# Two buffers for the stored block of values in the projection stage of a one-core attention and expert kernel

## The chip, the core and the metric

The kernel runs on one core of a Trainium2 chip. The metric is the device time of one execution in microseconds (us). PE is the matrix engine, DVE the vector engine, ACT the scalar engine, POOL the GpSimd engine and SP the engine that issues most transfers here. Each engine runs its own list of instructions in order, and engines wait for one another through semaphores.

## What is computed

The reference is one transformer layer on 2 sequences of 2048 tokens with 256 features: attention with 16 heads of 16 features and a relative position bias, then a layer norm, then one shared and eight routed feed-forward experts and a second layer norm. The part that this case is about comes first:

```
q = shape(hidden_states @ Wq + bq)
k = shape(hidden_states @ Wk + bk)
v = shape(hidden_states @ Wv + bv)
scores = jnp.einsum('bhqd,bhkd->bhqk', q * scale, k)
...
attn = jax.nn.softmax(scores.astype(jnp.float32), axis=-1).astype(scores.dtype)
ctx_out = jnp.einsum('bhqk,bhkd->bhqd', attn, v)
```

## The kernel before

**Projection.** The 4096 tokens are taken in 8 blocks of 512 (`NBLK`, index t). For each block PE transposes x (`turn_x`, L1340), multiplies it with the query and key weights (`project`, L1352, 24 products), transposes the next block's x, multiplies this block with the value weights (L1365, 24 products) and sums squares for the row norms (L1374). Every float32 operand is split into a high and a low part, so a product takes three matmuls. ACT moves the sums of q and k out of PSUM (L828 to L834) and makes the high part of the next x (L822). POOL squares q and k (L676, L678). DVE makes the other parts in one fixed order for each block (`project`, L981 to L999): `q_hi`, the low part of the next x, `k_hi`, `q_lo`, `k_lo`, the block of values `v_blk` (L993), then three steps on the norms (L997 to L999), the last of which lets PE transpose the x after the next.

**Stores.** Each block's four q and k parts and its values are stored to scratch tensors in memory by SP (`store_qkv`, L459 to L468), 512 KB each, from where every head later loads its own rows. The q and k parts have two buffers each, chosen by t % 2, and DVE waits for the store of block t - 2 before it writes `q_hi` (L981). `v_blk` has one buffer: DVE waits at L992 for the store of block t - 1 before it writes the block of values t.

**What SP does next, in program order.** Blocks 0 to 4 in a loop, each after a load of x for block t + 4; `store_bound(0)` (the softmax shifts of the first sequence, 4 transfers, L522 and L523); block 5; the loads of head 0 and sequence 0 (`load_qk`, L428 to L430, `load_v`, L435); block 6; the shift rows of these loads (L499); block 7; `store_bound(1)`; waits for all stores (L538 to L540); the loads of head 0 and sequence 1; the shift rows of these; two large fills of scratch memory with zeros (L575); then, for each later head, its loads, gated by attention sums that are done (`av_done`). A sequence's loads of one head are called its stack here.

**Attention.** PE makes scores (L1427), DVE adds the position bias to some of them (L1088), ACT takes exponentials (L866), PE multiplies with the values (L1443): 64 pairs of score blocks for each head, 32 for each sequence, 16 heads. PE goes through scores and sums in one fixed order and runs four pairs ahead of the exponentials. Before the first scores, DVE computes from the norms of all eight blocks whether a bound holds (`loose`, L1025), and PE, ACT, DVE and SP read it.

**Memory.** `k_hi0` and `k_lo0`, the buffers of the even blocks' k parts, lie in the pool `s_proj`, whose place the probabilities `probs` take over in attention. The other buffers, `x_blk2` and `x_blk3` among them, lie behind it in `s_late`.

The wait and the write that the change touches, in `project` of DVE:

```
dve.wait_ge(v_psum, t + 1)
dve.wait_ge(v_stored, (t + 1) * 16)
tt(v_blk[:, :, :], p_v.rearrange("p a (j c) -> p (a j) c", c=EMBD),
```

Of the kernel before, what the change touches and what calls it, by code (L numbers as in the profile page):

```python
# [30 lines left out]
FP32R = mybir.dt.float32r  # L31
# [6 lines left out]
P = 128  # L38
BATCH, SEQ, EMBD = 2, 2048, 256
# [8 lines left out]
CB = EMBD // P  # L48
BLK = 512
NBLK = TOKENS // BLK  # L50
JB = BLK // P
# [21 lines left out]
X_BUFS = 4  # L73
# [68 lines left out]
def build_program(nc, x_in, wq_in, bq_in, wk_in, bk_in, wv_in, bv_in, wo_in, bo_in, rel_in,  # L142
# [3 lines left out]
    sem = lambda name: ctx.enter_context(nc.semaphore(name))  # L146
# [7 lines left out]
    v_d = scratch("v_d", (TOKENS, EMBD), FP32)  # L154
# [16 lines left out]
    with ctx:  # L171
        def pool_of(stack):
            return lambda name, shape, dt=FP32: stack.enter_context(nc.sbuf_tensor(name, shape, dt))
# [32 lines left out]
        sb = pool_of(s_w)  # L206
# [3 lines left out]
        qk_parts = {n: [sb(f"{n}0", [P, CB, BLK], FP32R)] for n in ("q_hi", "q_lo")}  # L210
# [4 lines left out]
        sb = pool_of(s_bias)  # L215
# [6 lines left out]
        sb = pool_of(s_proj)  # L222
# [6 lines left out]
        bv_row = sb("bv_row", [P, EMBD])  # L229
        norm_ones = sb("norm_ones", [P, VCOLS], BF16)  # L230
        x_blk = [sb(f"x_blk{i}", [P, JB, EMBD]) for i in range(2)]
        qk_parts.update({n: [sb(f"{n}0", [P, CB, BLK], FP32R)] for n in ("k_hi", "k_lo")})
        squares = sb("squares", [P, 2, CB, BLK], BF16)
        q32, k32 = (sb(n, [P, CB, BLK]) for n in ("q32", "k32"))
        key_part, query_part = sb("key_part", [64, NBLK]), sb("query_part", [64, NBLK])
# [4 lines left out]
        sb = pool_of(s_attn)  # L240
# [8 lines left out]
        gen_hi = sb("gen_hi", [P, KC], FP32R)  # L249
        sb = pool_of(s_late)  # L250

        for n, parts in qk_parts.items():
            parts.append(sb(f"{n}1", [P, CB, BLK], FP32R))
        q_hi, q_lo, k_hi, k_lo = qk_parts.values()
        v_blk = sb("v_blk", [P, JB, EMBD])
        base = sb("base", [64, BATCH, EMBD], FP32R)
        x_blk += [sb(f"x_blk{i}", [P, JB, EMBD]) for i in range(2, X_BUFS)]
        s_late.close()
        s_attn.close()
        s_bias.close()  # L260
        sb = pool_of(s_ffn)
# [70 lines left out]
        norms_out = sem("norms_out")  # L332
# [3 lines left out]
        q_split, k_split = sem("q_split"), sem("k_split")  # L336
        squares_ready = sem("squares_ready")
        norm_psum = sem("norm_psum")
        qk_stored, v_stored = [sem(f"qk_stored{i}") for i in range(2)], sem("v_stored")
        gap_ready, gap_turned, loose_ready = sem("gap_ready"), sem("gap_turned"), sem("loose_ready")  # L340
        gen_loaded = [sem(f"gen_loaded{b}") for b in range(BATCH)]
        gen_scores, gen_added, gen_reduced = sem("gen_scores"), sem("gen_added"), sem("gen_reduced")
# [10 lines left out]
        acc_evac = sem("acc_evac")  # L353
        ctx_psum = sem("ctx_psum")
        ctx_normed = sem("ctx_normed")
        ctx_staged, x_res_loaded, x_res_ready = sem("ctx_staged"), sem("x_res_loaded"), sem("x_res_ready")
        a_in, a_out = sem("a_in"), sem("a_out")
        x1_ready, x1_kept = sem("x1_ready"), sem("x1_kept")
# [6 lines left out]
        f_xt_psum, f_xt_hi, f_xt_lo = sem("f_xt_psum"), sem("f_xt_hi"), sem("f_xt_lo")  # L365
# [15 lines left out]
        QK_STORES = 4  # L381
# [3 lines left out]
        p_xt, p_q, p_k, p_v = psum[:, 0:2, :], psum[:, 2:4, :], psum[:, 4:6, :], psum[:, 6:8, :]  # L385
# [34 lines left out]
        def load_qk(engine, h, b, loaded):  # L420
            keys = slice(b * SEQ, (b + 1) * SEQ)
            rows = bass.ds(h * HEAD_DIM, HEAD_DIM)
            for g in range(GROUPS):
                queries = slice(b * SEQ + g * Q_COLS, b * SEQ + (g + 1) * Q_COLS)
                r0 = g * GROUP
                both, high, far = slice(r0, r0 + 2 * HEAD_DIM), slice(r0 + 2 * HEAD_DIM, r0 + 3 * HEAD_DIM), slice(r0 + FAR_ROW, r0 + GROUP)
                for stack, src, cols, high_part in ((q_stack[b], q_d, queries, 1), (k_stack[b], k_d, keys, 0)):
                    engine.dma_start(stack[both, :].bitcast(FP32), src[rows, :, cols].rearrange("d a n -> (d a) n")).then_inc(loaded, 16)  # L428
                    engine.dma_start(stack[high, :].bitcast(FP32), src[rows, high_part, cols]).then_inc(loaded, 16)
                engine.dma_start(k_stack[b][far, :].bitcast(FP32),  # L430
                                 bass.AP(tensor=far_d.tensor, offset=h * (2 * FAR_LINE),
                                         ap=[[FAR_BLK, FAR_STEPS], [FAR_LINE, 2], [1, SEQ]])).then_inc(loaded, 16)
# [19 lines left out]
        def _(sp):  # L452
# [6 lines left out]
            def store_qkv(t, par):  # L459
                cols = bass.ds(t * BLK, BLK)  # L460
                sp.wait_ge(q_split, t + 2)
                for dst, src in ((q_d[:, 1], q_hi), (q_d[:, 0], q_lo)):
                    sp.dma_start(dst[:, cols].rearrange("(c p) n -> p c n", p=P), src[par][:, :, :].bitcast(FP32)).then_inc(qk_stored[par], 16)
                sp.wait_ge(k_split, t + 2)
                for dst, src in ((k_d[:, 0], k_hi), (k_d[:, 1], k_lo)):
                    sp.dma_start(dst[:, cols].rearrange("(c p) n -> p c n", p=P), src[par][:, :, :].bitcast(FP32)).then_inc(qk_stored[par], 16)
                sp.wait_ge(v_evac, t + 2)
                sp.dma_start(v_d[bass.ds(t * BLK, BLK), :].rearrange("(j p) c -> p j c", p=P), v_blk[:, :, :]).then_inc(v_stored, 16)  # L468

            load_x(0)  # L470
            for dst, src, loaded in zip(raw_qkv, (wq_in, wk_in, wv_in), qkv_loaded):
# [18 lines left out]
            for t in range(QB + 1):  # L490
                if t + X_BUFS < NBLK:
                    load_x(t + X_BUFS)
                store_qkv(t, t % 2)
# [32 lines left out]

            store_bound(0)
            store_qkv(QB + 1, (QB + 1) % 2)
            sp.wait_ge(far_stored, 4 * 16)
            sp.wait_ge(stacks_cleared, 2 * GROUPS * BATCH)  # L530
            load_qk(sp, 0, 0, stack_loaded[0])
            load_v(sp, 0, 0)
            store_qkv(NBLK - 2, 0)
            sp.wait_ge(shift_stored, SHIFT_STORES // 2 * 16)
            load_shift(0, 0)
            store_qkv(NBLK - 1, 1)
            store_bound(1)
            for stored in qk_stored:  # L538
                sp.wait_ge(stored, (NBLK // 2 + 1) * QK_STORES * 16)
            sp.wait_ge(v_stored, (NBLK + 1) * 16)  # L540
            load_qk(sp, 0, 1, stack_loaded[1])
            load_v(sp, 0, 1)
            sp.sem_inc(stacks_requested, 1)
# [387 lines left out]
        def _(dve):  # L931
# [8 lines left out]
            tt, ts, copy = nc.vector.tensor_tensor, nc.vector.tensor_scalar, nc.vector.tensor_copy  # L940

            for s, n in ((gen_reduced, 1), (gen_stored, 2 * 16), (q_split, 1), (k_split, 1), (v_evac, 1),
                         (norms_out, 1), *((stored, QK_STORES * 16) for stored in qk_stored), (v_stored, 16), (acc_evac, 1), (ctx_normed, 1), (x1_kept, 1), (a_out, 1), (f_xt_lo, 1),
                         (f1_done, 1), (hidden_done, 2), (y_evac, 1), (y_stored, 16)):
                dve.sem_inc(s, n)

# [33 lines left out]
            def project(t, par, turn, evac_next):  # L980
                dve.wait_ge(qk_stored[par], turn * (QK_STORES * 16) + QK_STORES * 16)  # L981
                dve.wait_ge(q_evac, t + 2)
                copy(q_hi[par][:, :, :], q32[:, :, :]).then_inc(q_high, 1)
                evac_next()
                dve.wait_ge(k_evac, t + 2)
                copy(k_hi[par][:, :, :], k32[:, :, :]).then_inc(k_high, 1)
                dve.wait_ge(q_high, t + 1)
                tt(q_lo[par][:, :, :], q32[:, :, :], q_hi[par][:, :, :], ALU.subtract).then_inc(q_split, 1)
                dve.wait_ge(k_high, t + 1)
                tt(k_lo[par][:, :, :], k32[:, :, :], k_hi[par][:, :, :], ALU.subtract).then_inc(k_split, 1)  # L990
                dve.wait_ge(v_psum, t + 1)
                dve.wait_ge(v_stored, (t + 1) * 16)  # L992
                tt(v_blk[:, :, :], p_v.rearrange("p a (j c) -> p (a j) c", c=EMBD),  # L993
                   bv_row[:, :].unsqueeze(1).to_broadcast([P, JB, EMBD]), ALU.add).then_inc(v_evac, 1)

                dve.wait_ge(norm_psum, t + 2)
                ts(shift[:, bass.ds(t * BLK, BLK)], p_norms[0:64, :], -NORM_MARGIN, None, ALU.mult)  # L997
                nc.vector.tensor_reduce(query_part[:, bass.ds(t, 1)], p_norms[0:64, :], AX.X, ALU.max)
                nc.vector.tensor_reduce(key_part[:, bass.ds(t, 1)], p_norms[64:P, :], AX.X, ALU.max).then_inc(norms_out, 1)  # L999
# [327 lines left out]
        def _(pe):  # L1327
# [106 lines left out]
            def sums(h, c, waited):  # L1434
                b, kc = divmod(c, KC)
                needs = 2 * c + 1
                if needs > waited:
                    pe.wait_ge(exp_done, h * PAIRS + needs + 1 + CREDIT_EXP)
                if kc == 0:
                    pe.wait_ge(acc_evac, h * BATCH + b + 1)  # L1440
                for half in range(2):
                    for slot, (_, qb) in enumerate(UNIT_PAIRS[2 * kc + half][0]):
                        last = mm(p_acc[VCOLS * qb:VCOLS * (qb + 1), :], v_stack[b][:, kc, :], probs[:, c % RING * QB + 2 * half + slot, :],  # L1443
                                  start=kc == 0, stop=kc == KC - 1)
                last.then_inc(av_done, 1)
                return max(needs, waited)
# [185 lines left out]
```

## Time and profile before

| | us |
|---|---|
| median of 3 runs | 1931.62 |
| lowest and highest | 1930.80 and 1932.34 |
| the profiled execution | 1930.43 |
| its span (first to last instruction) | 1928.3 |
| PE busy in it | 1761.3 (91%) |
| ACT busy in it | 1175.6 (61%) |

The profiled execution's own time holds 2.13 us outside of its span and is 1.19 us under the median. The projection takes up the first 104 us of the span, and attention runs from about 125 us on. Busy shares over the whole span say little of the projection, so its engines are read row by row. All starts below are in us from the start of the span.

### The profile page before, as it was taken

To read this page: it belongs to the slowest core of one execution; us is meant where nothing else is said; L and a number is where in the kernel's file an instruction comes from. 1 tells how busy PE (TensorE), PEld (TensorE's weight loads), DVE (VectorE), ACT (ScalarE), POOL (GpSimd) and SP (SyncE) were. 2 spreads that over 40 slices of the span, in tenths; PEclk is the share of its full clock that TensorE was granted. 3 is DMA by queue.
4 is the path that set the end of the run, shared out by engine and by line. 5 is a ranking of instruction groups with operands and counts; after the bars stand their busy time and mean duration, and the time that the engine had idled before them with its cause. 6 is when DMAs were issued, how large, how long until landed. Compare 5 with 4: busy or idle time off the path is not lost.

```text
span 1928.3 us, 34263 instructions
## 1 busy us (share of the span) xinstructions
PE 1761.3 (91%) x11023; PEld 979.5 (51%) x11024; DVE 665.1 (34%) x1500; ACT 1175.6 (61%) x1444; POOL 431.8 (22%) x260
## 2 busy tenths in 40 slices
PE   6949999999999999999999999999987999999950
PEld 5822222222222222222222388888876787888840
DVE  5832222222222222222222344434462333333335
ACT  2339999999999999999999823332321222222210
POOL 5335000000000000000000051111157956465027
PEclk9979999999999999999999999999998999999985
DMA  7898433424334242342423020000004223122014
GB/s 193 294 204 254 63 57 40 65 32 65 52 45 64 33 65 48 49 63 34 65 45 64 12 77 12 11 11 11 11 15 147 88 87 135 50 91 88 28 46 144
DMA packets 136996, 142.41 MB, mean 74 GB/s; under 512 B 77024, under 2 KB 111456, under 8 KB 132960
## 3 DMA queue, kind: packets, MB, share of 16 engines
q1 hardware_dynamic: 123392, 102.20, 26.2%
q0 software_dynamic: 11248, 39.16, 6.2%
q10 hardware_dynamic: 2320, 0.57, 0.2%
q8 instruction: 22, 0.36, 0.1%
q14 instruction: 14, 0.11, 0.0%
HBM read 99.50 MB, written 42.40 MB: 74 GB/s over the span
## 4 chain that ended last, share of the span: by engine, by line
PE 79%; SPq 5%; POOL 4%; DMA 3%; DVE 3%; ACT 3%; issue 3%; ACTq 0%; DVEq 0%; POOLq 0%
PE psum L1443 23%; PE psum L1427 19%; PE psum L1530 18%; PE psum L1541 9%; PE psum L1550 3%; ACT probs L866 3%; POOL y_rows L793 2%; SPq L575 2%; DMA x_stage<-sorted_x_d 2%; POOL sorted_x_d L767 2%; PE psum L1352 1%; PE psum L1490 1%; PE psum L1456 1%; PE psum L1485 1%; PE psum L1365 1%
## 5 line engine op out<-in xcount | busy, mean ns | idle before, releaser
L866 ACT ACTIVATE probs<-psum 128x1024 f32<-128x1024 f32 x1024 | 946.4, 1108 | 59.4 <-DVE psum L1088 36.3
L1443 PE MATMUL psum<-probs,v_stack 128*32 128x512 f32 x4096 | 546.5, 606 | 0.5 <-ACT probs L866 0.5
L1427 PE MATMUL psum<-q_stack,k_stack 64*128 64x512 f32 x2048 | 458.7, 491 | 19.6 <-ACT probs L866 14.8
L1427 PEld LDWEIGHTS psum<-q_stack,k_stack 64*128 64x128 f32 x2048 | 186.8, 184 | 547.7 <-ACT probs L866 519.4
L1088 DVE TENSOR_TENSOR psum<-psum,band 128x256 f32<-128x256 f32 (+3 forms) x608 | 217.0, 359 | 651.0 <-PE psum L1427 635.1
L1530 PE MATMUL psum<-w_parts,xt_hi 128*128 (+1 forms) x1088 | 352.0, 405 | 9.4 <-issue 5.8
L891 ACT ACTIVATE hidden<-psum 128x512 f32<-128x512 f32 x136 | 81.3, 598 | 323.7 <-PE psum L1530 323.7
L1530 PEld LDWEIGHTS psum<-w_parts,xt_hi 128*128 128x128 f32 x1088 | 202.7, 190 | 61.5 <-issue 17.7
L1530 PE MATMUL psum<-w_parts,xt_lo 128*128 (+1 forms) x544 | 216.7, 398 | 0.0
L734 POOL TENSOR_TENSOR x_res<-x_res,bo_row 128x1024 f32<-128x1024 f32 x8 | 19.2, 2395 | 868.2 <-DMA x_res<-in_L_attn_hidden_states 868.2
L1541 PE MATMUL psum<-w_parts,ht_hi 128*128 (+1 forms) x1088 | 203.3, 288 | 6.8 <-issue 3.4
L1176 DVE TENSOR_TENSOR hidden<-hidden,psum 128x512 f32<-128x512 f32 x136 | 93.6, 688 | 290.9 <-ACT hidden L891 290.9
L895 ACT ACTIVATE ht_hi<-psum 128x512 fp32r<-128x512 f32 x136 | 74.3, 596 | 193.2 <-PE psum L1550 193.2
L1541 PEld LDWEIGHTS psum<-w_parts,ht_hi 128*128 128x128 f32 x1088 | 169.3, 190 | 10.0 <-issue 6.8
L1541 PE MATMUL psum<-w_parts,ht_lo 128*128 (+1 forms) x544 | 153.8, 283 | 0.0
L1443 PEld LDWEIGHTS psum<-probs,v_stack 128*32 128x32 f32 x4096 | 81.0, 108 | 135.2 <-issue 129.1
L695 POOL TENSOR_TENSOR w_parts<-w_raw,w_parts 128x2048 fp32r<-128x2048 f32 x27 | 124.2, 4601 | 2.1
L1530 PEld LDWEIGHTS psum<-w_parts,xt_lo 128*128 128x128 f32 x544 | 103.2, 190 | 24.3
L694 POOL TENSOR_TENSOR w_parts<-w_raw,one_col 128x2048 fp32r<-128x2048 f32 x27 | 97.2, 3602 | 45.4 <-DMA w_raw<-in_L_ffn_W 28.0
L1541 PEld LDWEIGHTS psum<-w_parts,ht_lo 128*128 128x128 f32 x544 | 103.5, 190 | 0.0
L1181 DVE TENSOR_TENSOR ht_lo<-psum,ht_hi 128x512 fp32r<-128x512 f32 x136 | 87.9, 686 | 44.2 <-ACT ht_hi L895 43.8
L1550 PE MATMUL psum<-ident,hidden 128*128 128x128 f32 x544 | 72.0, 275 | 2.6 <-DVE hidden L1176 2.6
(182 smaller groups left out, 1038.7 us busy)
## 6 DMA issues: line engine op xcount, KB each, us to landing
w_raw<-in_L_ffn_W POOLq DMA_DIRECT2D x24, 1024.0 KB, 7.8
k_stack<-k_d SPq DMA_DIRECT2D x64, 256.0 KB
q_stack<-q_d SPq DMA_DIRECT2D x64, 128.0 KB
k_stack<-k_d SPq DMA_DIRECT2D x64, 128.0 KB
k_stack<-far_d SPq DMA_DIRECT2D x64, 112.0 KB
sorted_x_d<-zeros SPq DMA_DIRECT2D x1, 5120.0 KB, 38.9
x_stage<-sorted_x_d SPq DMA_DIRECT2D x37, 128.0 KB, 2.0
sorted_y_d<-y_sb SPq DMA_DIRECT2D x36, 128.0 KB, 1.7
```

The lines of the kernel that those rows point to most:

```text
L694: step(nc.gpsimd.tensor_tensor(high, raw, one_col[:, :].to_broadcast([P, WCOLS]), ALU.mult))
L695: done = nc.gpsimd.tensor_tensor(w_parts[:, slot, 1, m, :], raw, high, ALU.subtract)
L866: nc.scalar.activation(probs[:, at:at + 2, :], score_buf[BUF[n]], ACT.Exp).then_inc(exp_done, 1)
L891: nc.scalar.activation(hidden[:, half, :], f_h(half, 0), ACT.Gelu).then_inc(gelu_done, 1)
L1088: tt(here, here, add, ALU.add).then_inc(band_added, 1)
L1176: tt(hidden[:, half, :], hidden[:, half, :], f_h(half, 1), ALU.mult).then_inc(hidden_done, 1)
L1181: tt(ht_lo[:, part, :].rearrange("p i k -> p (i k)"), f_ht[:, half, :], ht_hi[:, part, :].rearrange("p i k -> p (i k)"), ALU.subtract).the ...
L1427: last = mm(buf[:, slot, :], k_stack[par][group, kc * P:(kc + 1) * P], q_stack[par][group, at:at + BLK], start=True, stop=True)
L1443: last = mm(p_acc[VCOLS * qb:VCOLS * (qb + 1), :], v_stack[b][:, kc, :], probs[:, c % RING * QB + 2 * half + slot, :], start=kc == 0, stop ...
L1530: last = mm(f_h(half, m), (xt_hi, xt_lo)[xp][:, c, :], w_parts[:, slot, wp, m, at:at + HALF], start=k == 0, stop=k == 3 * CB - 1)
L1541: last = mm(f_y, (ht_hi, ht_lo)[hp][:, i, :], w_parts[:, slot, wp, 2, i * EMBD:(i + 1) * EMBD], start=k == 0, stop=k == 3 * IC - 1)
L1550: last = nc.tensor.transpose(f_ht[:, half, i * P:(i + 1) * P], hidden[:, half, i * P:(i + 1) * P], ident[:, :])
```

## The change

The block of values gets two buffers and two semaphores, chosen by t % 2 as for q and k. DVE waits for the store of block t - 2 before it writes the values of block t. SP's last wait on value stores becomes two. `k_hi0` and `k_lo0` move to the pool behind the probabilities, and `x_blk2` and `x_blk3` take their place. No instruction is added, removed or put at another place on any engine, except for SP's second wait and a second start value of a semaphore on DVE.

```diff
-        qk_parts.update({n: [sb(f"{n}0", [P, CB, BLK], FP32R)] for n in ("k_hi", "k_lo")})
+        x_blk += [sb(f"x_blk{i}", [P, JB, EMBD]) for i in range(2, X_BUFS)]
...
+        qk_parts.update({n: [sb(f"{n}0", [P, CB, BLK], FP32R)] for n in ("k_hi", "k_lo")})
...
-        v_blk = sb("v_blk", [P, JB, EMBD])
+        v_blk = [sb(f"v_blk{i}", [P, JB, EMBD]) for i in range(2)]
...
-        x_blk += [sb(f"x_blk{i}", [P, JB, EMBD]) for i in range(2, X_BUFS)]
...
-        qk_stored, v_stored = [sem(f"qk_stored{i}") for i in range(2)], sem("v_stored")
+        qk_stored, v_stored = ([sem(f"{n}_stored{i}") for i in range(2)] for n in ("qk", "v"))
...
-                sp.dma_start(v_d[bass.ds(t * BLK, BLK), :].rearrange("(j p) c -> p j c", p=P), v_blk[:, :, :]).then_inc(v_stored, 16)
+                sp.dma_start(v_d[bass.ds(t * BLK, BLK), :].rearrange("(j p) c -> p j c", p=P), v_blk[par][:, :, :]).then_inc(v_stored[par], 16)
...
-            sp.wait_ge(v_stored, (NBLK + 1) * 16)
+            for stored in v_stored:
+                sp.wait_ge(stored, (NBLK // 2 + 1) * 16)
...
-                dve.wait_ge(v_stored, (t + 1) * 16)
-                tt(v_blk[:, :, :], p_v.rearrange("p a (j c) -> p (a j) c", c=EMBD),
+                dve.wait_ge(v_stored[par], turn * 16 + 16)
+                tt(v_blk[par][:, :, :], p_v.rearrange("p a (j c) -> p (a j) c", c=EMBD),
```

In DVE's list of start values, `(v_stored, 16)` becomes one such entry for each of the two semaphores.

## Rows read from the trace of the kernel before

**Rows 1.** Waits, 0 to 160: engine, line, releaser; total us, times, longest.

```profile
DVE v_blk L993 <- DMA v_d<-v_blk: 17.9, 3, 10.0
```

**Rows 2.** Timeline of DVE: start, us, line, what, idle before and releaser.

```profile
46.13 1.23 DVE L993 TENSOR_TENSOR v_blk<-psum,bv_row 128x1024 f32<-128x1024 f32 x1 [7.16 <-DMA v_d<-v_blk]
...
79.99 1.58 DVE L983 CAST q_hi<-q 128x1024 fp32r<-128x1024 f32 x1
...
115.94 1.22 DVE L993 TENSOR_TENSOR v_blk<-psum,bv_row 128x1024 f32<-128x1024 f32 x1 [10.03 <-DMA v_d<-v_blk]
...
121.42 0.14 DVE L1025 TENSOR_SCALAR loose<-bound_gap 1x1 int32<-1x1 f32 x1
128.25 0.70 DVE L1088 TENSOR_TENSOR psum<-psum,band 128x256 f32<-128x256 f32 x2 [6.69 <-issue]
```

**Rows 3.** Timeline of PE, ACT and POOL around block 2, one later POOL row.

```profile
36.25 0.40 PE L1374 MATMUL psum<-squares,norm_ones 128*32 128x512 bf16 x4
49.30 1.97 PE L1340 MATMUL psum<-ident,x_blk 128*128 128x128 f32 x8 [6.95 <-DVE key_part L999]
...
43.05 0.68 ACT L834 ACTIVATE k<-psum,bk 128x512 f32<-128x512 f32 x1
...
43.81 1.89 POOL L678 TENSOR_TENSOR squares<-k 128x1024 bf16<-128x1024 f32 x1 [0.82 <-ACT k L834]
...
79.13 1.89 POOL L676 TENSOR_TENSOR squares<-q 128x1024 bf16<-128x1024 f32 x1 [5.16 <-ACT q L829]
```

**Rows 4.** Chain that ended last, blocks 2 to 4: start, us, what.

```profile
51.27 3.55 PE psum L1365 x24
...
55.15 5.70 PE psum L1352 x24
60.84 0.87 PE psum L1340 x8
61.72 2.87 PE psum L1365 x24
```

**Rows 5.** Timeline of SP's issues, and the time to landing of L468's stores.

```profile
80.35 1.44 SPq L522 DMA_DIRECT2D shift_d<-shift  x1
...
84.06 1.43 SPq L523 DMA_DIRECT2D shift_d<-base  x1
...
110.59 2.32 SPq L499 DMA_DIRECT2D q_stack<-shift_d  x2
...
115.21 1.17 SPq L466 DMA_DIRECT2D k_d<-k_lo  x1
...
133.04 3.84 SPq L499 DMA_DIRECT2D q_stack<-shift_d  x2
...
137.62 33.35 SPq L575 DMA_DIRECT2D sorted_y_d<-zeros  x1
...
DMA to landing us min/median/max: 5.3/6.4/7.1
```

**Rows 6.** Chain that ended last, from the projection's end to head 1.

```profile
123.21 0.03 SPq L540
...
180.95 7.26 DMA v_stack<-v_d
```

**Rows 7.** Timeline of PE in attention's head 0 and at head 1's first scores.

```profile
124.68 1.65 PE L1427 MATMUL psum<-q_stack,k_stack 64*128 64x512 f32 x6 [3.61 <-issue]
...
157.43 0.90 PE L1427 MATMUL psum<-q_stack,k_stack 64*128 64x512 f32 x4
...
188.25 0.49 PE L1427 MATMUL psum<-q_stack,k_stack 64*128 64x512 f32 x2 [0.19 <-DMA v_stack<-v_d]
```

**Rows 8.** Windows: us, busy us (count) by engine, granted clock, DMA share, GB/s.

```profile
124.00:134.00 10.00, 5.58 (x20) 2.17 (x22) 1.13 (x3) 4.69 (x5) 2.18 (x3) 0.50 0.92 147
134.00:150.00 16.00, 16.00 (x108) 4.33 (x104) 3.81 (x11) 15.35 (x17) 9.35 (x18) 0.98 1.10 168
...
200.00:260.00 60.00, 58.92 (x392) 17.35 (x390) 16.23 (x44) 58.53 (x65) 0.00 (x0) 1.00 0.34 51
```

More of the change, by code:

```diff
@@ L942, in _ @@
             for s, n in ((gen_reduced, 1), (gen_stored, 2 * 16), (q_split, 1), (k_split, 1), (v_evac, 1),
-                         (norms_out, 1), *((stored, QK_STORES * 16) for stored in qk_stored), (v_stored, 16), (acc_evac, 1), (ctx_normed, 1), (x1_kept, 1), (a_out, 1), (f_xt_lo, 1),
+                         (norms_out, 1), *((stored, QK_STORES * 16) for stored in qk_stored), *((stored, 16) for stored in v_stored), (acc_evac, 1), (ctx_normed, 1), (x1_kept, 1), (a_out, 1), (f_xt_lo, 1),
                          (f1_done, 1), (hidden_done, 2), (y_evac, 1), (y_stored, 16)):
```

## The prediction

> **What bounds the kernel now.** I read the waits of the first 160 us first. DVE's write of the values waited three times for the store of the block before, 17.9 us in all [rows 1]. The timeline of DVE places the two long ones: 7.16 us at block 1, until 46.13, and 10.03 us at block 7, until 115.94 [rows 2]; the third, what is left, is 0.7 us. Then I asked who stood still because of them. At block 1, PE: it idled 6.95 us before 49.30, released by DVE's last norm step, so it had been ready at 42.35 [rows 3]. Between the two, PE works without such gaps: a block is 5.70 + 0.87 + 2.87 us and the norm products [rows 4]. At block 7 PE has finished the projection, and what is late is the flag `loose`, written at 121.42 + 0.14 = 121.56, and behind it the first scores at 124.68 and the first bias add at 128.25 [rows 2, 7].
>
> Last I followed the chain that ended last past this point. It does not go through the first scores of attention. It leaves SP's wait for the stores at 123.21, goes through the loads of sequence 1 and the two zero fills, whose issue alone holds SP for 33.35 us from 137.62, and then the loads of head 1, whose last lands at 180.95 + 7.26 = 188.21 [rows 5, 6]. PE starts head 1's scores at 188.25 and had waited 0.19 us for that load [rows 7]. So two chains meet at 188.2, attention's head 0 and SP's transfers, with nothing to spare. From there on both PE (58.92 of 60 us) and ACT (58.53) are full [rows 8]. **The gain of the kernel is what the later of the two chains gains.**
>
> **Block 1's wait.** The new wait is for a block that does not exist (block -1), so it costs nothing. DVE is free at 46.13 - 7.16 = 38.97 and the value products are done before PE's norm products at 36.25 [rows 2, 3]; the write and three norm steps end 7.16 earlier and let PE transpose x of block 3 at 42.35, where it was ready: its stall of 6.95 is gone. What is late next is `q_hi` of block 2, which must wait for block 0's q and k stores. These are ahead, on the same queue, of the value store that landed at about 46.1 [rows 2], so by then they are down at the latest. The high part of x is not late: ACT is free for it at 43.05 + 0.68 = 43.73 [rows 3]. Until 43.81 + 1.89 = 45.70 POOL squares k [rows 3]. At block 5 `q_hi` ran into such a squaring: it took 1.58 us, from 79.99, and ended at 81.57, 0.55 after POOL's end at 79.13 + 1.89 = 81.02 [rows 2, 3]. The same here ends `q_hi` at 46.25 (46.8 if the store is as late as 46.1). The low part of x follows in 1.2 us, at 47.45, and PE goes on with its norm products (0.4 [rows 3]) to block 3's products at 47.8. They stood at 55.15 [rows 4]. **Projection from block 3 on: 7.35 us earlier.** Without the brake on `q_hi`, PE bounds: 42.35 + 0.87 + 2.87 + 0.4 = 46.5, 8.7 us earlier; with the late store 47.8 + 0.55, 6.8. I take 7.35, between 6.8 and 8.7. In the 7.35 is 1.8 us of clock: after the stall the transposes took 1.97 us and the value products 3.55, where the next block has 0.87 and 2.87 [rows 3, 4].
>
> The Trainium skill, SBUF — State Buffer, section "SBUF: two separate sides", says that VectorE and GpSimd share a port pair as an exclusive lock, so that the one that comes second waits for the other's whole instruction. By that rule `q_hi` waits until 45.70 and then runs whole, which is what block 5's row shows to within 0.1 us; without it the sum would be 0.7 us larger.
>
> Later blocks keep the pace. PE's period is 5.70 + 0.87 + 2.87 + 0.4, 9.8 us [rows 3, 4]; SP's five stores and one load, at 1.2 to 1.4 us each as its issues in [rows 5], are some 8, so the queue catches up, and the 0.7 us wait falls behind PE's own work.
>
> **Block 7's wait.** DVE's write comes 10.03 + 7.35 = 17.4 us earlier, at 98.6, as the new wait is for block 5, long stored. `loose` is then written at about 104.2. Attention needs stack 0 as well: its shift rows were issued at 110.59 to 112.91 [rows 5], and with 7.35 less and some 6 us of queue they land at about 109 to 110; DVE's 6.69 us before the first add [rows 2] start at 104.2 to 105.2 and end near 111.5. So the first bias add comes at about 111.5 to 112 against 128.25: 16.4 us earlier. Sequence 1 is first used at 157.83 (the second pair of the row at 157.43), 141.4 then; its last load was issued by 136.88 [rows 5, 7], 129.3 then. 12 us are enough.
>
> **SP's chain.** It does not gain 17. From block 4's stores to 116.4 SP issues one transfer after the other, so all of this moves by 7.35. Block 7's k store was issued at 115.21 to 116.38 [rows 5]; its value store would follow at 109.0, and lands 5.3 to 7.1 later, 116.1 at most. `store_bound(1)` no longer waits for DVE. Its four issues take 5.1 us in a full queue (the first sequence's, from 80.35 to 84.06 + 1.43 [rows 5]), so 110.3 + 5.1 = 115.4. SP leaves its waits at 115.4 to 116.1, where it was 123.21: 7.1 to 7.8 us earlier, I take 7.7. The rest of the chain, fills and loads, is 65.0 us long (188.21 - 123.21) with the same transfers beside it, POOL's among them, since they are gated by SP. I keep it, plus or minus 1 us. **Head 1's loads land at 180.5.**
>
> **Where the other 9 us go.** PE reaches head 1's scores at 188.0 - 16.4 = 171.6 and stands there until 180.5, 8.9 us, with ACT dry behind it. **The gain at this point is 7.7.** A price comes with it. In a gap of 6.95 us the granted clock fell to 1.2 GHz, and the first 3.4 us of work after it cost the 1.8 us above; from 124 to 134 the clock was 0.50, and 0.98 from 134 on [rows 8]. PE leads this stretch, so I charge 1.7; the bounds are 0 (ACT hides it) and 3.4 (twice as long).
>
> The layout of the buffers changes no instruction and costs nothing: `x_blk2` and `x_blk3` are read for the last time in block 7, before the probabilities are written.
>
> **Sum.** 7.7 - 1.7 = 6.0 us. From the profiled 1930.43 that gives 1924.4, and from the median, 1.19 higher, **1925.6 us**. From the bounds: at worst 6.6 - 1.0 - 3.4 = 2.2 us of gain, at best 8.7 + 1.0 = 9.7, so 1922 to 1929.5.
>
> **Rivals.**
> *All three waits come back.* If the fills' end moves with attention's start, 16.4 us are gained: 1915.2. The Trainium skill's Trainium Kernel Development and Optimization, "Best Practices", recommends double buffering for overlap of transfer and compute, and the plain reading of it would be this. Speaking for it, DVE alone loses 17.9 us; against it, SP's 33.35 us issue stands between, fed by SP's order and not by DVE [rows 5, 6]. 0.05.
> *The transfer takes the place of the wait.* If block 0's or 1's q and k stores hold `q_hi` for as long as the value store held the values, the projection gains nothing, only block 7's wait is gone, SP's chain gains at most the 0.5 us between the stores' landing and 123.21, and the new stall costs 1.7: 1932.8. For it: the value store is only one transfer behind on the same queue. Against: q_hi needed block 0's stores at 49.2 and would now need them at 45, when they are nearly down. 0.11.
> *Slower: the clock stays low after the new stall.* At half clock PE, full at 58.92 of 60 [rows 8], loses half a us in each. It has eaten the 7.7 after 15 us of attention and is 0.2% slower after 23; at 27 us it would be 13.5 - 7.7 = 5.8 slower, 1937.4. For it: the ten us from 124 on all ran low. Against: PE was busy in 5.58 of these only, and in the next 16, all busy, the mean is 0.98 [rows 8]. 0.04.
>
> **Chances.** The forecast has 0.80. 0.2% is 3.9 us, about what a measurement of this kernel can tell from no change; a gain under 3.9 us is within the forecast's bounds and takes 0.05 of it. So faster 0.75 + 0.05 = 0.80, same 0.05 + 0.11 = 0.16, slower 0.04. The range is the forecast's own, 1922.0 to 1929.5.
>
> **What would show it.** In the changed profile: no wait of `v_blk` for its store; block 3's products near 47.8 and `q_hi` of block 2 stretched; the first add near 112; SP leaving the stores' waits near 115.5 and the loads of head 1 landing near 180.5; PE with a gap of some 9 us before head 1's first scores and a low clock after it. It is wrong if that gap is missing, if the fills end at another distance from 123.21, or if `q_hi` of block 2 waits beyond 46.8.

## The result, and the profile after

| | before | changed |
|---|---|---|
| median of 12 runs each, taken side by side | 1933.86 us (1930.80 to 1937.83) | 1927.86 us (1924.45 to 1930.13) |
| ratio, 95% interval | | 0.9968 [0.9959, 0.9977] |
| profiled execution, its span | 1930.43, 1928.3 | 1929.21, 1927.5 |

The change gains 0.32%, 6.2 us by the ratio; 6.0 were forecast. The median before came out 2.2 us higher than the one first shown, so the absolute 1927.86 lies above the 1925.6 of the forecast, within its range.

The two profiled executions sit at opposite ends of their spreads: the one before was quicker than all 12 runs beside it, the one after is among the four longest of its 12. So their spans differ by 0.8 us only. I therefore use them for where time moved, not for how much, and took a second profile of both kernels.

The waits of the first 200 us, changed kernel (engine, line, releaser: total us, times, longest). No row of `v_blk` is left, where [rows 1] had 17.9 us:

```profile
PE psum L1428 <- DMA v_stack<-v_d: 11.6, 1, 11.6
...
PE psum L1428 <- DMA q_stack<-shift_d: 6.1, 1, 6.1
...
DVE q_hi L984 <- DMA k_d<-k_lo: 4.9, 1, 4.9
```

Three waits have come in its place: PE's for head 1's loads, PE's for the shift rows of the first stack, which now set attention's start, and DVE's for block 0's k store. The timeline of DVE (start, us, what, [idle before <- releaser]), against [rows 2]:

```profile
38.51 1.22 DVE L994 TENSOR_TENSOR v_blk<-psum,bv_row 128x1024 f32<-128x1024 f32 x1
...
46.56 0.69 DVE L984 CAST q_hi<-q 128x1024 fp32r<-128x1024 f32 x1 [4.94 <-DMA k_d<-k_lo]
...
101.18 1.23 DVE L994 TENSOR_TENSOR v_blk<-psum,bv_row 128x1024 f32<-128x1024 f32 x1
...
106.66 0.14 DVE L1026 TENSOR_SCALAR loose<-bound_gap 1x1 int32<-1x1 f32 x1
...
113.29 0.43 DVE L1089 TENSOR_TENSOR psum<-psum,band 128x256 f32<-128x256 f32 x1 [6.49 <-PE psum L1428]
```

Block 1's values are written at 38.51 and block 7's at 101.18, without a wait. But `q_hi` of block 2 now stands 4.94 us for block 0's k store. The first bias add comes 15.0 us earlier (113.29 against 128.25). The chain that ended last (start, us, what), against [rows 4, 6]:

```profile
49.27 6.80 PE psum L1353 x24
56.07 0.87 PE psum L1341 x8
56.95 2.87 PE psum L1366 x24
...
119.33 0.03 SPq L541
...
133.39 33.79 SPq L576
...
177.26 7.44 DMA v_stack<-v_d
```

SP leaves its waits at 119.33, 3.9 us earlier than the 123.21 of before; then come the same fills and loads, and head 1's last load lands at 184.70, only 3.5 earlier than 188.21. PE's timeline shows the same, against [rows 7]:

```profile
172.67 0.50 PE L1428 MATMUL psum<-q_stack,k_stack 64*128 64x512 f32 x2 [0.33 <-ACT probs L867]
...
184.75 0.80 PE L1428 MATMUL psum<-q_stack,k_stack 64*128 64x512 f32 x2 [11.58 <-DMA v_stack<-v_d]
```

PE is ready for head 1 some 12 us sooner than SP's loads, and stands for 11.58 us. What that does to the clock is in the windows (stretch, length, then busy us and count of PE, PEld, DVE, ACT, POOL; then granted clock, DMA share, GB/s):

```profile
46.00:49.00 3.00, 0.35 (x4) 0.14 (x4) 2.41 (x3) 0.00 (x0) 0.00 (x0) 0.86 1.03 341
49.00:56.10 7.10, 7.10 (x30) 5.58 (x27) 6.08 (x8) 1.27 (x2) 1.30 (x1) 0.82 1.05 377
172.70:184.70 12.00, 0.47 (x2) 0.15 (x2) 0.30 (x1) 1.86 (x2) 7.93 (x2) 0.57 0.70 132
184.70:190.00 5.30, 5.09 (x24) 1.33 (x24) 1.32 (x3) 2.85 (x3) 0.00 (x0) 0.68 0.00 0
...
190.00:1089.00 899.00, 882.12 (x5808) 261.81 (x5808) 244.17 (x663) 871.11 (x945) 3.63 (x3) 1.00 0.35 51
...
1089.00:1093.00 4.00, 3.92 (x18) 1.04 (x22) 1.90 (x6) 3.39 (x5) 0.00 (x0) 0.57 0.00 0
```

Behind the gap PE runs 5 us at a clock of 0.68, then at full clock for 899 us, and drops once more, to 0.57, in head 15. Before, the same stretch had

```profile
1089.00:1093.00 4.00, 2.50 (x16) 0.89 (x16) 1.55 (x6) 4.00 (x5) 0.90 (x1) 1.00 0.19 67
```

How much of the gain is left at the end of attention is read from ACT's last group of exponentials: before, then changed.

```profile
1103.97 3.04 ACT L866 ACTIVATE probs<-psum 128x1024 f32<-128x1024 f32 x3 [0.86 <-DVE psum L1088]
```

```profile
1103.41 3.05 ACT L867 ACTIVATE probs<-psum 128x1024 f32<-128x1024 f32 x3 [0.86 <-DVE psum L1089]
```

0.56 us in this pair. So of 15.0 us at the start of attention 11.5 went into the gap (3.5 were left at head 1), and 2.9 of those 3.5 were lost up to this point, where the rows show two spells of low clock.

### The profile page after: what moved, and what is told of

It reads as the page before. It is cut to its first block, busy times and chain, and to the rows that moved or that the text cites. A ratio compares the mean times of both kernels' runs of the same rounds, so it can differ in the third digit from the quotient of the medians.

```text
span 1927.5 us, 34265 instructions
## 1 busy us (share of the span) xinstructions
PE 1761.1 (91%) x11023; PEld 975.5 (51%) x11024; DVE 666.6 (35%) x1500; ACT 1176.0 (61%) x1444; POOL 432.0 (22%) x260
## 4 chain that ended last, share of the span: by engine, by line
PE 80%; SPq 4%; POOL 4%; DMA 4%; DVE 3%; ACT 3%; issue 3%; ACTq 0%; DVEq 0%; POOLq 0%
PE psum L1444 24%; PE psum L1428 19%; PE psum L1531 17%; PE psum L1542 9%; PE psum L1551 3%; ACT probs L867 2%; PE psum L1353 2%; POOL y_rows L794 2%; DMA x_stage<-sorted_x_d 2%; SPq L576 2%; POOL sorted_x_d L768 2%; PE psum L1491 1%; PE psum L1457 1%; PE psum L1486 1%; PE psum L1496 1%
```

## The experiments

The theory is the one of the forecast: attention's head 0 and SP's transfers meet at head 1, and the later of the two decides. Its rivals are that each wait removed counts by itself, or that something else (the moved buffers, the clock) makes the difference. All times are beside the kernel before on the same chip; its medians there were 1933.45, 1933.94 and 1934.57 us. "us by ratio" is the ratio minus 1, times that median.

| kernel | median, us | ratio [95%] | us by ratio |
|---|---|---|---|
| changed | 1927.86 | 0.9968 [0.9959, 0.9977] | -6.2 |
| layout_only | 1932.54 | 0.9994 [0.9983, 1.0004] | -1.2 |
| half_copies | 1937.72 | 1.0017 [1.0007, 1.0027] | +3.3 |
| block7_waits | 1925.86 | 0.9954 [0.9942, 0.9966] | -8.9 |
| block7_free | 1937.22 | 1.0016 [1.0006, 1.0027] | +3.1 |
| fills_late_one | 1932.15 | 0.9996 [0.9987, 1.0005] | -0.8 |
| fills_late_two | 1913.75 | 0.9895 [0.9879, 0.9910] | -20.3 |
| late_block7_waits | 1927.91 | 0.9959 [0.9945, 0.9972] | -7.9 |
| late_block7_free | 1923.18 | 0.9940 [0.9925, 0.9954] | -11.6 |

Several expectations missed. half_copies was expected 1 to 4 us under the changed kernel and came out 9.9 over it; one_again missed in where it put the spread. fills_late_two (19.7 us by the medians) and block7_waits (7.6) gained more than their 13 to 16 and 5 to 7; block7_free, late_block7_waits and late_block7_free came out 1.2, 1.9 and 0.2 us above their ranges.

**Second profiles of both kernels (two_again, one_again).** Nothing is edited.

> The changed kernel unaltered, a second profile. Its first profiled execution had 1929.21 us, its median is 1927.86. Theory: gaps and waits are the same, while the landing of the early stores moves by 1 to 2 us from execution to execution, and with it block 3's products (47 to 50) and the loads of head 1 (PE's gap before them 8 to 12 us).

> The kernel before unaltered, a second profile. Its first profiled execution had 1930.43 us, its median over all runs is 1933. Theory: the chain through SP decides, so that an execution that is slower by 1 to 4 us has head 1's first scores later than 188.25 by as much, behind the loads, with a gap of PE there; if instead head 1 starts at 188.25 again, the spread comes from a later stage.

The second execution of the changed kernel took 1926.61 us. DVE:

```profile
44.38 1.32 DVE L984 CAST q_hi<-q 128x1024 fp32r<-128x1024 f32 x1 [2.92 <-DMA k_d<-k_lo]
...
110.52 0.43 DVE L1089 TENSOR_TENSOR psum<-psum,band 128x256 f32<-128x256 f32 x1 [6.62 <-PE psum L1428]
```

its chain,

```profile
47.51 5.67 PE psum L1353 x24
...
57.28 5.67 PE psum L1353 x24
...
116.49 0.03 SPq L541
...
181.59 0.80 PE psum L1428 x2
```

Here block 0's last store is down 2 us sooner. `q_hi` waits 2.92, is stretched to 1.32 beside POOL and ends at 45.70, 0.54 after POOL's squaring. Block 3's products start at 47.51 and run at full clock, and block 4's at 57.28: 7.7 us earlier than the 64.95 of before, where the first profile had 60.18, 4.8 earlier. SP leaves at 116.49 and head 1 starts at 181.59, 6.7 earlier. Of this, 3.8 are left at the last exponentials (1100.15). So these two executions of one kernel differ by 2.6 us, and by 3.3 at the last exponentials, and on the way to it one 512 KB store landed at 44.3 or at 46.4 us. Two profiles of edited kernels below (block7_waits, late_block7_waits) had it late as well: `q_hi` at 46.52 and 46.67, block 4's products at 60.32 and 60.44. fills_late_two has the wait too (4.99 us, block 3's products in 6.84), but with all of it some 2.3 us earlier.

The rows also show where the 2 us come from. The store took 6.5 us to land in both executions, but SP issued it at 39.92 in the first and at 37.80 in the second, each 18.3 us behind its write of the bias line, at 21.59 and 19.45. That write waits for DVE's last step on the line, here in the first and in the second execution:

```profile
19.73 1.83 DVE L972 TENSOR_SCALAR bias_line<-bias_line,rel_t 16x192 f32<-16x192 f32 x1
```

```profile
19.11 0.31 DVE L972 TENSOR_SCALAR bias_line<-bias_line,rel_t 16x192 f32<-16x192 f32 x1
```

In the first this step stands beside POOL's squaring of block 0's k (19.52 to 21.45) and ends 0.11 us after it; in the second it is over before that squaring starts at 19.56. In both profiles before it took 0.31 us, and SP's write stood at 20.09 and 20.07. No wait or write that the change edits stands ahead of this step, so whether it meets the squaring looks like chance of the execution; that was not tested.

The second execution before took 1932.26 us, 1.8 more than the first. Its waits for `v_blk` were much the same, and its last exponentials came 0.8 us later. This was not SP's chain, which had been expected to decide: head 1's scores had no gap in front of them (188.41, with 0.34 us of waiting for ACT, not for a load), and attention itself had begun 0.8 us later (first bias add at 129.09). The other 1.0 us arose behind attention and I did not follow it: from the start of this last group to the end of the span the profiles of all kernels show 824.1 to 827.5 us, whatever had been changed ahead of it.

**The moved buffers alone (layout_only).** The kernel before with one buffer of values, `k_hi0` and `k_lo0` beside the projection's late buffers, and `x_blk2`, `x_blk3` in the memory of the probabilities:

```
-        qk_parts.update({n: [sb(f"{n}0", [P, CB, BLK], FP32R)] for n in ("k_hi", "k_lo")})
+        x_blk += [sb(f"x_blk{i}", [P, JB, EMBD]) for i in range(2, X_BUFS)]
...
+        qk_parts.update({n: [sb(f"{n}0", [P, CB, BLK], FP32R)] for n in ("k_hi", "k_lo")})
...
-        x_blk += [sb(f"x_blk{i}", [P, JB, EMBD]) for i in range(2, X_BUFS)]
```

> The kernel before with only the change of memory: the even blocks' k parts behind the probabilities, x_blk2 and x_blk3 in their old place, one buffer of values. Every theory so far: no measurable change (within 0.2% of before), since no instruction or wait differs. A gain or loss over 2 us would mean that the place of a buffer matters, and a part of the changed kernel's 6 us would be its.

0.9994, with 1 inside the interval. The layout does nothing that can be told from no change, though the interval would hold a gain of up to 3.3 us. In its profile the last exponentials start at 1104.86, where they did before (1103.97 and 1104.75), so what the changed kernel gains is put down to the second buffer.

**Block 0's store sooner (half_copies).** The changed kernel with half as many copies of the bias line in scratch memory, so that SP's write of 1152 KB ahead of block 0's stores becomes 576 KB. The loads of the bias bands, on POOL's and ACT's queues, become twice as many at half the size.

```
-    COPIES = 32
+    COPIES = 16
```

> The changed kernel with 16 instead of 32 copies of the bias lines in scratch memory: the bias store ahead of block 0's stores in SP's queue is halved (1152 to 576 KB), the loads of the bias tables are twice as many. Theory: in the changed kernel q_hi of block 2 waits 4.9 us for block 0's k store because that queue is full from the bias store on. Then block 0's stores land 4 to 7 us earlier here, q_hi of block 2 waits 0 to 1 us, block 3's products start 2 to 4 us earlier than 49.2 at the full clock, SP leaves its waits for the stores 2 to 4 us earlier than 119.33, and the time is 1 to 4 us under the changed kernel's, if the twelve more loads on ACT and POOL do not hold the first bias add. Rival: the queue is bound by the blocks' own stores; then the wait stays at some 5 us and the time at that of the changed kernel.

DVE:

```profile
41.93 1.62 DVE L984 CAST q_hi<-q 128x1024 fp32r<-128x1024 f32 x1
...
120.17 0.70 DVE L1089 TENSOR_TENSOR psum<-psum,band 128x256 f32<-128x256 f32 x2 [17.30 <-issue]
```

the chain in the projection,

```profile
46.47 5.70 PE psum L1353 x24
...
56.26 5.67 PE psum L1353 x24
```

and SP:

```profile
115.10 0.91 SPq L428 DMA_DIRECT2D q_stack<-q_d  x1
...
129.18 45.83 SPq L576 DMA_DIRECT2D sorted_y_d<-zeros  x1
```

In the projection this is what it was made for. The wait of `q_hi` is gone, and block 4's products start 8.7 us earlier than before, at full clock. `q_hi` takes 1.62 us next to POOL's squaring of q instead of 0.69, and PE never waits for it. SP is out of its waits by 115.10, 4.3 us sooner than the changed kernel's first profile (119.39 for the same load). Yet the kernel is 9.9 us slower than the changed one by the medians, and 7.6 at the last exponentials (1110.98). The issue of the second fill took 45.83 us instead of 33.79 beside twice as many band loads, and head 1's scores, which wait for `v_stack` as in the changed kernel, started at 192.43, 7.7 later than 184.75. A faster projection gains nothing where the fills hold SP for longer. That the added band loads are what lengthens the issue was not tried by itself. That the first bias add waited as well (17.30, for a band) costs nothing, as head 1 waits for SP longer.

**One wait of two (block7_waits, block7_free).** Each is the changed kernel with one of the two waits of before put back, the first at block 7, the second at all other blocks:

```
                 dve.wait_ge(v_stored[par], turn * 16 + 16)
+                if isinstance(t, int) and t == NBLK - 1:
+                    dve.wait_ge(v_stored[1 - par], turn * 16 + 32)
```

```
                 dve.wait_ge(v_stored[par], turn * 16 + 16)
+                if not (isinstance(t, int) and t == NBLK - 1):
+                    dve.wait_ge(v_stored[1 - par], turn * 16 + 16 * (1 + par))
```

> The changed kernel, but DVE's write of the values of block 7 waits for block 6's store again as before. Block 1's and block 6's waits stay away. Theory: SP's chain still gains what the projection gains (4 to 7 us), attention starts that much earlier instead of 15, the two chains meet again at head 1 with a gap of PE under 3 us, no low clock there; the time is that of the changed kernel or 1 to 2 us less, 5 to 7 under before. Rival: block 7's wait of 10 us is what brings the gain; then at most 2 us under before.

> The changed kernel, but for blocks 0 to 6 DVE's write of the values waits for the store of the block before again, so that only block 7's wait of 10 us is gone. Theory: SP's chain starts as late as before (SP leaves its waits for the stores at 122.7 to 123.2), attention starts some 9 us earlier, and PE has a gap of some 9 us before head 1 with a low clock behind it; the time is that of before to 2 us more (1931 to 1936). Rival: block 7's wait brings the gain; then 5 us or more under before.

block7_waits, DVE and PE (in the profile shown, block 0's store was late, as in the changed kernel's first profile):

```profile
111.46 1.23 DVE L996 TENSOR_TENSOR v_blk<-psum,bv_row 128x1024 f32<-128x1024 f32 x1 [10.16 <-DMA v_d<-v_blk]
...
124.15 0.70 DVE L1091 TENSOR_TENSOR psum<-psum,band 128x256 f32<-128x256 f32 x2 [7.07 <-issue]
```

```profile
183.47 0.74 PE L1430 MATMUL psum<-q_stack,k_stack 64*128 64x512 f32 x4 [0.33 <-ACT probs L867]
```

block7_free, DVE and PE:

```profile
105.22 1.23 DVE L996 TENSOR_TENSOR v_blk<-psum,bv_row 128x1024 f32<-128x1024 f32 x1
...
117.47 0.70 DVE L1091 TENSOR_TENSOR psum<-psum,band 128x256 f32<-128x256 f32 x2 [6.63 <-PE psum L1430]
```

```profile
188.44 0.80 PE L1430 MATMUL psum<-q_stack,k_stack 64*128 64x512 f32 x2 [11.24 <-DMA v_stack<-v_d]
```

With block 1's wait gone and block 7's back, attention starts only 4.1 us earlier than before, but SP's loads are just in time, PE has no gap at head 1, and the whole gain is there: 0.9954, and 4.0 us at the last exponentials of this profile (1099.97). With block 7's wait gone alone, attention starts 10.8 us earlier, and head 1 starts at 188.44, where it was (188.25); SP leaves its waits by 123.16, as before. All of it goes into the gap, and the kernel is slower than before, 3.1 us by ratio and 3.1 at the last exponentials (1107.08). **That is the price of the gap and its clock**, with SP's chain unmoved. Block 7's wait, 10 of the 17.9 us, was worth nothing with the fills where they are; removing it alone costs.

**The fills behind head 1's loads (fills_late_one, fills_late_two).** SP loads head 1 first and issues the zero fills then; the first on the kernel before, the second on the changed one.

```
-for lines in (sorted_x_d, sorted_y_d[SURE_TILES * P:, :]):
-    ...
-with sp.Fori(1, HEADS) as h:
+def load_head(h):
     ...
+load_head(1)
+for lines in (sorted_x_d, sorted_y_d[SURE_TILES * P:, :]):
+    ...
+with sp.Fori(2, HEADS) as h:
+    load_head(h)
```

> The kernel before with only the fills moved behind head 1's loads. Theory: in the kernel before the two chains meet at 188.2 with 0.19 us of waiting, so moving the fills alone gains 0 to 0.5 us (1931 to 1934, no measurable change), and the 13 to 16 us of the other kernel of this call need both edits. Rival: the fills slow attention down in any case; then this one gains some 8 to 10 us as well.

> The changed kernel with the two zero fills issued by SP after head 1's loads instead of before them. Theory: of the 15 us by which attention starts earlier, all but a few are lost because head 1's loads stand behind the fills on SP. Then this kernel has no 11.6 us gap of PE before head 1's first scores, attention keeps its earlier start, and the time is 13 to 16 us under the kernel before (about 1917). Rival: the lost microseconds go elsewhere (low clock, attention at another pace), the fills have nothing to do with it; then the time stays at some 1927, 6 under before.

fills_late_one on DVE and PE: attention starts, and head 1 follows, where they did before.

```profile
127.86 0.70 DVE L1092 TENSOR_TENSOR psum<-psum,band 128x256 f32<-128x256 f32 x2 [6.71 <-issue]
```

```profile
187.59 0.73 PE L1431 MATMUL psum<-q_stack,k_stack 64*128 64x512 f32 x4 [0.34 <-ACT probs L870]
```

fills_late_two on SP, PE and ACT, with ACT's first exponentials of the kernel before ahead of its own:

```profile
150.81 0.41 SPq L435 DMA_DIRECT2D v_stack<-v_d  x1
...
181.20 5.21 SPq L583 DMA_DIRECT2D sorted_x_d<-zeros  x1
186.45 10.98 SPq L583 DMA_DIRECT2D sorted_y_d<-zeros  x1
```

```profile
170.86 0.74 PE L1432 MATMUL psum<-q_stack,k_stack 64*128 64x512 f32 x4 [0.34 <-ACT probs L871]
```

```profile
128.88 4.69 ACT L866 ACTIVATE probs<-psum 128x1024 f32<-128x1024 f32 x5 [27.66 <-DVE psum L1088]
```

```profile
112.34 4.69 ACT L871 ACTIVATE probs<-psum 128x1024 f32<-128x1024 f32 x5 [18.10 <-DVE psum L1093]
...
1087.40 3.05 ACT L871 ACTIVATE probs<-psum 128x1024 f32<-128x1024 f32 x3 [0.86 <-DVE psum L1093]
```

Alone, moving the fills gives 0.8 us within an interval around zero, as attention's own chain ends at the same time. Together with the second buffer it gives 20.3 us, and the two edits alone give 6.2 and 0.8: each chain hid the other. Head 0's last and head 1's first scores now stand together, in the row at 170.86, without a gap. ACT's first exponentials are 16.5 us earlier than before (112.34 against 128.88) and its last 16.6: what was won at the start of attention is all there at its end. This is the best version, and faster than both kernels. The two profiled executions are 16.8 us apart, and behind attention they differ by 0.2 only (824.5 and 824.3). The rest up to 20.3 lies in the spread: the profiled execution before was 3.0 us under the median beside these runs.

**One wait of two again, with the fills late (late_block7_waits, late_block7_free).** The same two edits on fills_late_two.

> The kernel with two buffers and the fills behind head 1's loads (1913.75 us), with block 7's write of the values waiting for block 6's store again. With the fills in their old place this wait cost nothing (1925.86 against the changed kernel's 1927.86). Theory: with SP's fills out of the way attention's start is what counts, so the same wait now costs what it takes: attention starts 9 to 12 us later than 112.3 and the time is 1922 to 1926. Rival: the wait is hidden in any case; then 1912 to 1916.

> The same kernel (two buffers, fills behind head 1's loads) with the waits for the store of the block before put back for blocks 0 to 6, so that only block 7 is free. With the fills in their old place this was 3 us slower than before (1937.22). Theory: attention starts 5 to 8 us later than 112.3 with no gap of PE before head 1; the time is 1918 to 1923, 10 to 15 under before. Rival: freeing block 7 is bad for the kernel by itself; then no faster than before.

ACT in the one and in the other:

```profile
125.37 4.69 ACT L871 ACTIVATE probs<-psum 128x1024 f32<-128x1024 f32 x5 [28.64 <-DVE psum L1095]
...
1100.36 3.05 ACT L871 ACTIVATE probs<-psum 128x1024 f32<-128x1024 f32 x3 [0.86 <-DVE psum L1095]
```

```profile
120.21 4.69 ACT L871 ACTIVATE probs<-psum 128x1024 f32<-128x1024 f32 x5 [16.71 <-DVE psum L1095]
...
1095.89 3.04 ACT L871 ACTIVATE probs<-psum 128x1024 f32<-128x1024 f32 x3 [0.86 <-DVE psum L1095]
```

Now both waits count. Putting block 7's back costs 13.0 us at the start of attention and 13.0 at its end, 14.2 by the medians and 12.4 by the ratios; putting the others back costs 7.9, 8.5, 9.4 and 8.7. Some 2.5 us of what the profiles show is not the waits': SP wrote the bias line at 21.80 and 21.83 here and at 19.33 in fills_late_two, and block 4's products stand at 60.44 in late_block7_waits and at 57.91 there, ahead of any wait put back. What is left of the 13.0 is near the 11.01 us for which block 7's write waits. The same edit, freeing block 7, costs 3.1 us by ratio with the fills in front of head 1's loads (block7_free against before) and brings 12 to 14 with the fills behind. The changed kernel is 2.0 us slower than block7_waits too, but their two intervals overlap, so this difference alone shows nothing.

## Why the prediction came out

**Held.** *The gain of the kernel is what the later of the two chains gains*: the eight edited kernels that were timed all follow it. SP's chain from its waits to head 1 was forecast at 65.0 us and measured 184.75 - 119.33 = 65.4 and 181.59 - 116.49 = 65.1 (77.3 in half_copies, with its longer fill). The layout is free (layout_only). Freeing block 7 only feeds a gap of PE at head 1 (block7_free). The sum, 6.0, is close to the 6.2 measured, though not by its terms.

**Mis-sized.** *Projection from block 3 on: 7.35 us earlier* measured 4.8 in the first profile and 7.7 in the second. The step took block 0's q and k stores as down when POOL lets `q_hi` go, or at 46.1 at the latest, and missed what follows if they are late. In the first profile the store held `q_hi` to 46.56; PE was busy for 0.35 of the 3 us to 49 and then made block 3's products at a clock of 0.82, in 6.80 us instead of 5.70. In the second profile, where PE stood for 1.56 us, they took 5.67. These are 1.5 us of late start (49.27 against 47.8) and 1.1 of clock. The lower bound, 6.8, had only the first half us of it. half_copies shows that the store is the cause of the lateness: with the store early, block 4's products are 8.7 us ahead, which is the upper bound that the step had worked out for `q_hi` without a brake. The brake is in that run too, but an earlier one: `q_hi` runs beside POOL's squaring of q and ends at 43.55.

*SP leaves its waits at 115.4 to 116.1* measured 119.33 and 116.49. In the first profile the value store was issued at 112.25 instead of 109.0 and took 7.06 us to land, at the long end of the 5.3 to 7.1 of [rows 5]; in the second it was issued at 109.11 and took 7.36, longer than any of these. The step had it right that the stores' landing or `store_bound` decides; it was the landing.

*They land at about 109 to 110*, of the shift rows, is a small slip: the later of the two issues ended at 112.91, which less 7.35 and with 6 us of queue is 111.6. PE waited for them until 112.45 and 109.69, and the first bias add came at 113.29 and 110.52, around the 111.5 to 112 forecast.

*8.9 us* of gap measured 11.58 and 11.36, since head 1's loads were 4.2 and 1.0 us later than the 180.5 forecast, and PE was there at 173.2 and 170.2, 1.6 later and 1.4 sooner than 171.6.

*I charge 1.7* for the clock was too small. Block 7's freeing costs 3.1 us with SP unmoved. In the changed kernel 2.9 us were lost in each profile between head 1 and the last exponentials (3.5 to 0.56, and 6.7 to 3.8). In the first some 1.5 of it came right behind the gap, as charged, and 1.4 in head 15, which no row before had shown. The bound of 3.4 holds it.

So by the terms that the profiles show the gain at the end of attention is 0.56 us in the first pair and 4.6 in the second (1104.75 against 1100.15), not 6.0; the 12 runs give 6.2, with an interval of 4.4 to 7.9. Both profiled executions before were short, 3.4 and 1.7 us under the medians beside them, and the first one after was 1.4 above its own, which covers much of the difference; what makes them so was followed only as far as block 0's store. The mechanism is shown; **that the total agrees to 0.2 us is in part luck, as SP's chain gained less than forecast (3.5 and 6.7 against 7.7) and the gap cost more.**

**The rivals.** *All three waits come back* would need the fills' end to move with attention; it did not (the gap of 11.6), and came nearly true once the fills were moved (fills_late_two, 16.5 us at the start of attention). *The transfer takes the place of the wait* is true in part: in the first profile a wait of 4.94 us for block 0's k store stands where 7.16 stood, and takes 2.55 of the 7.35. *The clock stays low* did not come: after 190 us the clock is 1.00 for 899 us.

The Trainium skill's SBUF — State Buffer, section "SBUF: two separate sides", says of the port pair that VectorE and GpSimd share that the instruction which starts first holds it to its end while the other blocks; on VectorE's side it names some kinds of instruction, an fp32 copy within SBUF among them. The traces agree nearly: `q_hi` takes 1.32 us in two_again and 1.62 in half_copies, and in both it ends some 0.55 us after POOL's squaring, where the rule as the forecast used it would have 0.69; in the first profile, with the squaring over at 45.28, it takes 0.69. That the brake is worth 0.7 us, as the forecast says beside it, does not follow from its own 7.35 and 8.7, which are 1.35 apart.

## What to carry to other kernels

A wait that is removed is worth what is left at the next place where two chains meet: follow both to there before adding anything up, and put the wait back singly to see which one paid. A transfer of many us in an in-order queue ahead of a load that is wanted soon can hide a gain wholly; moved alone it shows nothing, on top of the other edit it gave 14 us here. And a store that comes in time today may be the next wait if its consumer is made earlier; here it went with 3 us of difference between executions.

## What was not expected

**A second spell of low clock, 900 us after the gap.** It is in all four traces that have the gap of 11 us or more at head 1 (both of the changed kernel, block7_free and half_copies) and in none of the eight without it, among them the two block-7-waits kernels, where PE is as little busy at that place (3.48 and 3.42 of 5 us, against 3.42 in the changed kernel). Head 15 took 70.56 us instead of 69.20 from its first to its last exponentials in the first profile. Why a gap at 175 us goes with a drop at 1090 us was not tried and stays open.

**The issue of the same fill** held SP for 32.8 to 33.8 us beside POOL's loads of bands and weights, 45.8 with twice as many band loads, and 11.0 behind head 1's loads, when these were over.

**Runs of one kernel** differ by 5.7 us (changed) and 7.0 to 8.5 (before). Between the two profiles of the changed kernel, block 0's store goes with some 3 us, and it follows from DVE's step on the bias line; the part behind attention was not followed.
